# Two sweeps over pairs of nodes in a four-layer graph network: the second sweep's buffers, its tail and the symmetric scores rebuilt, and a fourth store buffer in the first sweep

### Which function is being tuned?

```python
D = jnp.abs(x[:, :, None, :] - x[:, None, :, :])       # (32, 256, 256, 128)
h = jnp.einsum('bijc,oc->bijo', D, W1) + b1            # 64 channels
m = jnp.mean(h, axis=(0, 1, 2))                        # over all graphs and pairs
v = jnp.mean((h - m) ** 2, axis=(0, 1, 2))
h = (h - m) / jnp.sqrt(v + EPS) * g1 + be1
h = _leaky(h)                                          # max(h, 0.01 h)
s = jnp.einsum('bijo,uo->biju', h, W2)[..., 0] + b2[0]
s = jnp.where(A_init > 0, s, NEG)
A = jax.nn.softmax(s, axis=-1)
y = jnp.einsum('bij,bjc->bic', A, x)
y = y @ Wg.T + bg
y = _leaky(batch_norm(y) * gg + beg)                   # statistics over all graphs
out = jnp.concatenate([x, y], axis=2) @ Wt.T + bt
```

### Which lines change?

In the first sweep the kept products go to four outgoing buffers instead of three, and the order in which steps use them changes.

In the second sweep there are 13 load buffers instead of ten, six rectified buffers instead of four, and three buffers each for the made differences and for their mapped products instead of two. The room comes from `YG`: `y` of each graph is written over the graph's features in `XR`, and the residual, which was loaded graph by graph into `XR` from GpSimd's queue, is loaded as one 4 MB transfer into `YG` after the last score. Step 9 is no longer rectified and reduced with two weights but mapped on ScalarE, made leaky on VectorE and reduced with one. Symmetric scores were made by four products with the identity and four of the transposed operand, summed in PSUM; now there are four transposes, and VectorE adds the graph's own blocks of `U` after the mask in three additions. The pieces of the tail move to later steps. A few constants are built later, and some semaphores are shared.

```diff
--- before.py
+++ after.py
@@ -38,25 +38,25 @@
 MADE = len(MADE_AT)
-STORE_SLOT = (0, 1, 2, 0, 1, 2, 0, 1, 2, 0, 1, 2, 1)
-STORE_SLOTS = 3
+STORE_SLOT = (0, 1, 2, 3, 0, 1, 2, 3, 0, 1, 2, 3, 2)
+STORE_SLOTS = 4
 COPY_ON_DVE = (1, 9)
...
-LOAD_SLOTS = 10
-RECT_SLOTS = 4
+LOAD_SLOTS = 13
+RECT_SLOTS = 6
 RECT_ON_DVE = (0, 2, 5, 7, 10, 11)
-RECT_ON_ACT = (1, 4, 6, 9, 12, 15)
-LEAKY_KEPT = 14
+RECT_ON_ACT = (1, 4, 6, 12, 15)
+LEAKY_KEPT = (9, 14)
 RECT_AT = tuple(sorted(RECT_ON_DVE + RECT_ON_ACT))
-RECT_LEAD = 3
+RECT_LEAD = 4
 DIFF_LEAD, ABS_LEAD, PAIR_LEAD, AFFINE_LEAD, LEAKY_LEAD = 10, 7, 5, 3, 2
...
-S_OUT_AT, EXP_AT, YG_OUT_AT = 1, 14, 8
-FULL_AT, TR_AT, YG_AT = 10, 1, 6
-MASK_AT, NORM_AT, TRC_AT, BY_AT = 12, 0, 4, 10
-MASK_LOAD_AT = 8
+S_OUT_AT, EXP_AT, YG_OUT_AT = 1, 0, 10
+FULL_AT, TR_AT, YG_AT = 12, 3, 8
+MASK_AT, NORM_AT, TRC_AT, BY_AT = 14, 2, 6, 12
+MASK_LOAD_AT = 12
@@ -165,10 +165,11 @@
         SPARE = MN[:, :].bitcast(F32)
-        MD = [ARENA[:, 2 * i * CHUNK:2 * (i + 1) * CHUNK] for i in range(2)]
-        MADE_OUT = [unit(4 + i) for i in range(2)]
-        K = [unit(6 + i) for i in range(6)] + [SPARE[:, i * CHUNK:(i + 1) * CHUNK] for i in range(4)]
-        RECT = [SPARE[:, (4 + i) * CHUNK:(5 + i) * CHUNK] for i in range(RECT_SLOTS)]
+        AFTER = [YG[:, i * CHUNK:(i + 1) * CHUNK] for i in range(8)]
+        MD = [ARENA[:, 2 * i * CHUNK:2 * (i + 1) * CHUNK] for i in range(2)] + [YG[:, 0:2 * CHUNK]]
+        MADE_OUT = [unit(4), unit(5), AFTER[2]]
+        K = [unit(6 + i) for i in range(6)] + [SPARE[:, i * CHUNK:(i + 1) * CHUNK] for i in range(7)]
+        RECT = [SPARE[:, 7 * CHUNK:8 * CHUNK]] + AFTER[3:8]
@@ -362,15 +362,16 @@
             alike = loads_of_slot(at)
-            eng.wait_ge(back_b[at % LOAD_SLOTS], (pair * len(alike) + alike.index(at) + 1) * 16)
+            eng.wait_ge(back_b[at % LOAD_SLOTS], (pair * len(alike) + (alike.index(at) + 1 + B * STORE_SLOT.count(at % LOAD_SLOTS))) * 16)
...
-            r = RECT_AT.index(k) - RECT_SLOTS
-            if r >= 0:
-                eng.wait_ge(score_b, b * STEPS + RECT_AT[r] + 1)
+            r = RECT_AT.index(k)
+            if r >= RECT_SLOTS:
+                eng.wait_ge(score_b, b * STEPS + RECT_AT[r - RECT_SLOTS] + 1)
             elif has(b - 1):
-                eng.wait_ge(score_b, (b - 1) * STEPS + RECT_AT[r] + 1)
+                before = max(i for i in range(len(RECT_AT)) if i % RECT_SLOTS == r)
+                eng.wait_ge(score_b, (b - 1) * STEPS + RECT_AT[before] + 1)
@@ -473,6 +474,7 @@
             sp.wait_ge(score_b, B * STEPS)
+            sp.dma_start(YG[:, :], resid[:, :]).then_inc(x_back, 16)
             sp.dma_start(MN[:, :], masks[:, :]).then_inc(mask_back, 16)
@@ -586,16 +583,17 @@
             def gathered(b):
...
                 pool.tensor_copy(H[:, 0, :, :].rearrange("p t f -> p (t f)"), xr(b)).then_inc(hw_b, 1)
-
-            def load_resid(b):
-
-                pool.wait_ge(yg_b, b + 1)
-                wait(pool, x_back[b % 2], b // 2 * 16)
-                pool.dma_start(xr(b), bass.AP(resid, b * N, [[B * N, P], [1, N]])).then_inc(x_back[b % 2], 16)
@@ -608,12 +606,9 @@
-                wait(pool, full_b, b)
+                wait(pool, own_b, b)
                 pool.dma_start(U[:, :, :], skew[:, :, :].rearrange("t p j -> p t j")).then_inc(u_in, 16)
-                if b > 0:
-                    load_resid(b - 1)
             gathered(B - 1)
-            load_resid(B - 1)
@@ -755,21 +750,19 @@
                 act.wait_ge(diff_b, b * MADE + q + 1)
-                act.activation(MD[(u + q) % 2], MD[(u + q) % 2], ACT.Abs).then_inc(abs_b, 1)
+                act.activation(MD[q], MD[q], ACT.Abs).then_inc(abs_b, 1)
...
                 act.wait_ge(pair_b, b * MADE + q + 1)
-                if q >= 2:
-                    act.wait_ge(score_b, b * STEPS + MADE_AT[q - 2] + 1)
-                elif has(b - 1):
-                    act.wait_ge(score_b, (b - 1) * STEPS + MADE_AT[q - 2] + 1)
-                act.activation(MADE_OUT[(u + q) % 2], PW[(u + q) % 2], ACT.Identity, bias=SHIFT1, scale=SCALE1).then_inc(affine_made, 1)
+                if has(b - 1):
+                    act.wait_ge(score_b, (b - 1) * STEPS + MADE_AT[q] + 1)
+                act.activation(MADE_OUT[q], PW[(u + q) % 2], ACT.Identity, bias=SHIFT1, scale=SCALE1).then_inc(affine_made, 1)
...
                 wait_loaded(act, pair, u, k)
-                if k == LEAKY_KEPT:
+                if k in LEAKY_KEPT:
                     act.activation(K[slot_of(u, k)], K[slot_of(u, k)], ACT.Identity, bias=SHIFT1, scale=SCALE1).then_inc(affine_kept, 1)
@@ -784,7 +777,7 @@
                     p, v, at = after(pair, u, RECT_LEAD, k)
-                    if has(p * 2 + v) and (at in RECT_ON_ACT or at == LEAKY_KEPT):
+                    if has(p * 2 + v) and (at in RECT_ON_ACT or at in LEAKY_KEPT):
                         from_kept(p, v, at)
@@ -792,20 +785,20 @@
                     act.wait_ge(yg_b, b)
-                    act.activation(YG[:, bass.ds((b - 1) * N, N)], PS[1][:, 0:N], ACT.Identity, bias=BG).then_inc(ygs_b, 1)
-                if not has(b):
-                    return
-                if k == S_OUT_AT:
-
-                    act.wait_ge(score_b, (b + 1) * STEPS)
-                    wait(act, skewed, b * 32 + 16 if not isinstance(b, int) or b > 0 else 0)
-                    act.activation(SS[:, :], SCORE[parity], ACT.Identity, bias=C0).then_inc(s_out, 1)
-                if k == EXP_AT:
-                    act.wait_ge(max_b, b + 1)
+                    act.activation(xr(b - 1), PS[1][:, 0:N], ACT.Identity, bias=BG).then_inc(ygs_b, 1)
+                if k == EXP_AT and has(b - 1):
+                    act.wait_ge(max_b, b)
                     for t in range(T):
...
                     ins.then_inc(exp_b, 1)
+                if not has(b):
+                    return
+                if k == S_OUT_AT:
+
+                    act.wait_ge(score_b, (b + 1) * STEPS)
+                    wait(act, skewed, b * 32 + 16 if not isinstance(b, int) or b > 0 else 0)
+                    act.activation(SS[:, :], SCORE[parity], ACT.Identity, bias=C0).then_inc(s_out, 1)
             for k in range(ABS_LEAD):
@@ -1042,7 +1036,7 @@
                 wait(pe, affine_made, b * MADE + q - 1)
-                pair_matmuls(MD[(u + q) % 2], PW[(u + q) % 2]).then_inc(pair_b, 1)
+                pair_matmuls(MD[q], PW[(u + q) % 2]).then_inc(pair_b, 1)
@@ -1052,9 +1046,9 @@
                     pe.wait_ge(leaky_made, b * MADE + q + 1)
-                    terms = [(W2P, MADE_OUT[(u + q) % 2])]
-                elif k == LEAKY_KEPT:
-                    pe.wait_ge(leaky_kept, b + 1)
+                    terms = [(W2P, MADE_OUT[q])]
+                elif k in LEAKY_KEPT:
+                    pe.wait_ge(leaky_kept, b * len(LEAKY_KEPT) + LEAKY_KEPT.index(k) + 1)
                     terms = [(W2P, K[slot_of(u, k)])]
@@ -1101,12 +1095,8 @@
                     wait(pe, mask_b, b)
-                    blocks = [(U[:, 0, 0:P], U[:, 0, 0:P]), (U[:, 0, P:N], U[:, 1, P:N]),
-                              (U[:, 1, P:N], U[:, 0, P:N]), (U[:, 1, 0:P], U[:, 1, 0:P])]
-                    for i, (own, other) in enumerate(blocks):
-                        dst = PS[0][:, i * P:(i + 1) * P]
-                        pe.matmul(dst, ident[:, :], own, start=True, stop=False)
-                        ins = pe.matmul(dst, other, ident[:, :], start=False, stop=True)
+                    for i, other in enumerate((U[:, 0, 0:P], U[:, 1, P:N], U[:, 0, P:N], U[:, 1, 0:P])):
+                        ins = pe.transpose(PS[0][:, i * P:(i + 1) * P], other, ident[:, :])
                     ins.then_inc(full_b, 1)
@@ -1474,8 +1464,9 @@
             def made_differences(b, u, q):
-                wait(dve, pair_b, b * MADE + q - 1)
-                dve.tensor_tensor(pairs(MD[(u + q) % 2]), ahead(b, MADE_AT[q]), here(b, MADE_AT[q]),
+                if has(b - 1):
+                    dve.wait_ge(pair_b, (b - 1) * MADE + q + 1)
+                dve.tensor_tensor(pairs(MD[q]), ahead(b, MADE_AT[q]), here(b, MADE_AT[q]),
                                   ALU.subtract).then_inc(diff_b, 1)
@@ -1493,10 +1484,10 @@
                         dve.wait_ge(affine_made, (p * 2 + v) * MADE + MADE_AT.index(at) + 1)
-                        leaky(MADE_OUT[(v + MADE_AT.index(at)) % 2], leaky_made)
-                    if k == LEAKY_KEPT - 1:
-                        dve.wait_ge(affine_kept, pair * 2 + (u + 1))
-                        leaky(K[slot_of(u, LEAKY_KEPT)], leaky_kept)
+                        leaky(MADE_OUT[MADE_AT.index(at)], leaky_made)
+                    if k + 1 in LEAKY_KEPT:
+                        dve.wait_ge(affine_kept, (pair * 2 + u) * len(LEAKY_KEPT) + LEAKY_KEPT.index(k + 1) + 1)
+                        leaky(K[slot_of(u, k + 1)], leaky_kept)
                     p, v, at = after(pair, u, RECT_LEAD, k)
@@ -1521,7 +1512,7 @@
                     dve.wait_ge(ygs_b, b)
```

(69 more changed lines are left out.)

### Where does the old version spend its time?

How to read it: one execution, slowest core, us unless ns; L and a number is a source line. 1 busy time by engine, 2 the same in 40 slices (tenths; PEclk the granted TensorE clock), 3 DMA queues, 4 the chain that set the end, 5 groups by cost and what they waited for, 6 DMA issues and landing times.

```text
span 2823.6 us, 52799 instructions
## 1 busy us (share of the span) xinstructions
PE 2200.1 (78%) x16456; PEld 1020.5 (36%) x16456; DVE 2350.1 (83%) x3695; ACT 2269.3 (80%) x2600; POOL 1565.5 (55%) x1226
## 2 busy tenths in 40 slices
PE   3777776677777777777777777689989999998677
PEld 3666665212222111111212222134444444444466
DVE  5999997798898889889888988877777777777566
ACT  2777775789999999999999999877777777777366
POOL 4466665978988888898889888511111111111000
PEclk8999998889999999999999999999999999999689
DMA  3001000434444344444444444488887878788201
GB/s 96 25 28 34 28 21 14 177 148 165 171 163 171 162 170 165 166 168 165 170 163 171 163 171 163 185 319 290 306 308 286 326 286 320 280 295 319 97 21 39
DMA packets 157712, 488.29 MB, mean 173 GB/s; under 512 B 19024, under 2 KB 44688, under 8 KB 157392
## 3 DMA queue, kind: packets, MB, share of 16 engines
q1 hardware_dynamic: 148832, 469.82, 44.0%
q0 software_dynamic: 6224, 17.03, 1.7%
q10 hardware_dynamic: 2592, 0.66, 0.1%
HBM read 252.32 MB, written 235.13 MB: 173 GB/s over the span
## 4 chain that ended last, share of the span: by engine, by line
issue 25%; ACT 23%; PE 21%; DVE 21%; DMA 7%; POOL 2%; ACTq 1%; DVEq 1%; SPq 0%; POOLq 0%
ACT ARENA L735 12%; PE PSUM L1069 7%; ACT YG L746 6%; DVE SM L1389 5%; PE PSUM L1013 4%; DMA STATS<-skew 4%; DVE ARENA L1238 3%; ACT YG L735 3%; DMA ARENA<-kept 2%; DVE YG L1376 2%; DVE YG L1297 2%; PE PSUM L1029 2%; DVE ARENA L1376 1%; PE PSUM L1138 1%; DVE mx L1252 1%
## 5 line engine op out<-in xcount | busy, mean ns | idle before, releaser
L586 POOL TENSOR_TENSOR ARENA<-HT 128x2048 f32<-128x2048 f32 x256 | 921.6, 3627 | 85.0 <-PE PSUM L1029 84.7
L1029 PE MATMUL PSUM<-ARENA,W1T 128*64 128x512 f32 x3072 | 750.3, 620 | 274.6 <-ACT YG L746 266.6
L735 ACT ACTIVATE ARENA<-ARENA 128x2048 f32<-128x2048 f32 x384 | 729.4, 1933 | 76.0 <-DVE ARENA L1376 69.7
L1389 DVE BATCH_NORM_STATS2 SM<-PSUM 128x6 f32<-128x512 f32 x1024 | 649.4, 686 | 53.3 <-PE PSUM L1029 47.6
L1029 PEld LDWEIGHTS PSUM<-ARENA,W1T 128*64 128x64 f32 x3072 | 194.3, 138 | 812.0 <-issue 681.8
L746 ACT ACTIVATE YG<-PSUM 128x1024 f32<-128x1024 f32 x352 | 365.0, 1037 | 1.9 <-DVE SM L1389 1.7
L1029 PE MATMUL PSUM<-YG,W1T 128*64 128x512 f32 x1024 | 250.5, 616 | 62.4 <-ACT YG L746 62.4
L607 POOL DMA_DIRECT2D skew<-HT x32 | 17.7, 552 | 505.9 <-ACT HT L802 489.2
L1376 DVE TENSOR_TENSOR ARENA<-HT,PSUM 128x2048 f32<-128x2048 f32 x128 | 291.2, 2275 | 0.0
L586 POOL TENSOR_TENSOR YG<-HT 128x2048 f32<-128x2048 f32 x64 | 231.7, 3620 | 69.8 <-PE PSUM L1029 68.0
L776 ACT ACTIVATE MN<-ARENA,PC 128x1024 f32<-128x1024 f32 x144 | 164.5, 1144 | 122.5 <-DMA ARENA<-kept 67.6
(11 more groups left out here) (242 smaller groups left out, 3726.5 us busy)
## 6 DMA issues: line engine op xcount, KB each, us to landing
kept<-YG SPq DMA_DIRECT2D x416, 512.0 KB, 2.6
ARENA<-kept SPq DMA_DIRECT2D x288, 512.0 KB, 5.4
MN<-kept SPq DMA_DIRECT2D x128, 512.0 KB, 7.7
ARENA<-in_adj_dram SPq DMA_DIRECT2D x32, 256.0 KB, 2.7
STATS<-skew POOLq DMA_DIRECT2D x32, 256.0 KB, 3.3
resid<-YG SPq DMA_DIRECT2D x32, 128.0 KB, 1.7
masks<-MN SPq DMA_DIRECT2D x1, 4096.0 KB, 11.2
H<-masks SPq DMA_DIRECT2D x32, 128.0 KB, 6.1
```

The source lines that it names most:

```text
L586: pool.tensor_tensor(pairs(PD[k % RING]), ahead(b, k), here(b, k), ALU.subtract).then_inc(diff_pool, 1)
L735: act.activation(PD[k % RING], PD[k % RING], ACT.Abs).then_inc(abs_a, 1)
L1029: ins = pe.matmul(lane(phase, k)[half * MID:(half + 1) * MID, c * 512:(c + 1) * 512], W1T[:, :], split[:, 2 * c:2 * c + 2, half, :], start ...
L1389: ins = dve.bn_stats(BNS[:, k * 12 + i * 6:k * 12 + i * 6 + 6], lane(phase, k)[:, i * 512:(i + 1) * 512])
```

### How fast was the old version?

| | before |
|---|---|
| time, median of 3 runs | 2824.9 us (2824.78 to 2826.58) |
| profiled execution | 2825.43 us, span 2823.6 us |
| TensorE busy | 2200.1 us (78%) |
| VectorE busy | 2350.1 us (83%) |
| ScalarE busy | 2269.3 us (80%) |
| GpSimd busy | 1565.5 us (55%) |
| read from and written to HBM | 252.32 MB, 235.13 MB |

### What was expected?

ScalarE was taken to bound the first sweep, VectorE and DMA the second at 650 us. 2825 - 54 - 83 + 4 = 2692 us, plus 6 for reappearing waits, gave 2698, range 2655 to 2750 for 8 times in 10.

### Did it help?

The kernel now needs 2.4% less time.

| | before | after |
|---|---|---|
| time, median | 2824.84 us | 2756.26 us |
| ratio, 95% interval | | 0.9756 [0.974, 0.9773] |
| span of the profiled execution | 2823.6 us | 2757.0 us |
| first score product starts | 1845.2 us | 1838.2 us |
| last score product starts | 2628.0 us | 2555.8 us |

So the change gains 68.6 us where 127 were forecast. By the two traces everything up to the end of the first sweep is 7.0 us shorter, the second sweep 65.2 us shorter (782.8 to 717.6), and what follows it 5.6 us longer.

The account below looks back on a forecast made before the run.

Parts of the forecast that it names:

- First sweep: ScalarE limits; a fourth outgoing buffer removes the store waits and 54 us of ScalarE's waiting; 6 us allowed for reappearing waits.
- that stake: First sweep: 31 of ScalarE's waits for VectorE's late difference, about 1.8 us each, 54 us; the first, 15.2 us, excluded.
- Second sweep: From 783 us to 700, 83 less, with most but not all waits for loads and skewed scores gone.
- The mis-sized term: TensorE in the second sweep: 724 us of work less 94 for symmetric scores and 20 for step 9, about 610.
- step 9: Second sweep: one weight instead of two saves eight products, 0.61 us a graph, 20 us of TensorE's time.
- VectorE and DMA: Second sweep: the limit moves to VectorE at 648 us and the DMA engines at 650.
- The deeper buffers: Second sweep: more buffers, with a tail two steps later, take out most waits for loads and skewed scores; sweep 700 us.
- Behind the sweep: After the second sweep: the 4 MB residual load delays the last graph's skewed transfers, 4 us more.
- The strongest way to end slower: Second sweep: VectorE's longer stream delays made products and softmax 5 us a graph, about 2850 us; slower overall: 0.02.

### Why was the prediction wrong?

The kernel gained 68.6 us, where 127 were forecast. The main cause of the gain is the second sweep, 65.2 us shorter by the traces. It needs three parts of the change together: putting the load ring back from 13 to ten buffers costs 59.4 us, the transposes back to products 42.6 us, the tail's pieces back to their steps 40.3 us. These prices add up to far more than the gain, so they overlap: each was taken with the other two parts in place. What one of them alone would bring to the kernel before was not run.

The main cause of the shortfall is the first sweep: 48 us were forecast for it (54, less 6 kept back) and 7.0 came, since a copy of VectorE that GpSimd holds up took the time that the store's wait had taken. That is 41 us of the missing 58; some 18 more are missing in the second sweep and 2 behind it. The direction was right.

- **First sweep: 54 us forecast, with 6 kept back; 7.0 us measured.** The step that failed is that ScalarE's 54 us of waiting go with the store waits, because VectorE has room behind ScalarE. The store waits did go, all 83.6 us. (With four buffers the copy follows the last store from its buffer by five kept products, not by the four that were forecast, which changes nothing here.) But the next instruction of VectorE, a copy of two float32 values a partition from SBUF to SBUF, now lasts 2.75 us in the median instead of 0.16, until GpSimd's subtraction ends. The two delays lay over each other in the kernel before, the first booked as a wait for a DMA, the second not visible at all. With that copy in two pieces of one value each, the changed kernel took 2683.65 us instead of 2756.26; with the same edit and three store buffers it took 2817.36 us, a ratio of 0.9974 to the kernel before. Neither edit alone frees the per-graph wait, both together shorten the first sweep by 78 us (7.0 and 71). The Trainium skill, "SBUF — State Buffer", section "SBUF: two separate sides", says that VectorE and GpSimd share a pair of ports as an exclusive lock, held for a whole instruction, when VectorE is in a two-port mode or reads two SBUF inputs; "VectorE: DVE Perf Modes", section "Mode 2×_2P — use both read ports for one tensor", puts `tensor_copy` in SBUF among the operations that can use it. The trace agrees: the copy ends at 1095.87 us, GpSimd's instruction at 1095.84. With one value in each copy nothing is held, and with GpSimd idle the copy of two values took 0.17 us. That the ports are the cause is this reading; the hold itself, and what removes it, are shown.

- **The size of that stake was also read too small.** It was priced at 31 times 1.8 us; the single wait of 15.2 us was set aside as the first. It was one long hold of the same copy (13.6 us in the kernel before, 16.2 in the one after). It went with the others when the copy was split. In the kernel before, where the other holds lay under the store's waits, splitting the copy gained 7.5 us.

- **Second sweep: 83 us forecast, 65.2 measured.** The mis-sized term is TensorE. I forecast that 724 us of its work would fall to 610; it fell to 651. The products of the symmetric scores were charged with the sum of two groups, 56.5 and 53.6 us. These two alternate and overlap in the trace, so each group's busy time counts the overlap again. Putting these products back changed TensorE's busy time by 42 us and the kernel's time by 42.6, less than half of the 94 I took. The same holds for step 9: eight products occupy a busy interval of 0.61 us but follow each other every 0.43 us, and with two weights there again TensorE was busy for 14 us more and not 20, and the kernel took 8.4 us more (the intervals of the two overlap a little). These two make 56 of the 73 us by which TensorE's busy time fell. The waits may have a part in the rest: with the tail's pieces put back, TensorE was busy for 663 us, 12 more, with as many products.

- **VectorE and DMA: 648 and 650 us forecast, 640 and 639 measured.** Nearly right, although the three additions took 0.99 us a graph where 0.8 were reckoned. But the limit did not move to these two, as forecast: TensorE stayed the busiest. The sweep took 67 us more than TensorE's 651; I had allowed 50 over 650. That all waits would not go was right, and for the loads it is the ring's doing: with ten load buffers ScalarE and VectorE wait 97 us for loads in the sweep, with 13 never.

- **The deeper buffers as one item.** The forecast named "more buffers" without asking which. The third made buffer is worth nothing (2757.37 us without it). The ring is worth nearly all: 59.4 us of the 63.5 that both cost when taken away. The two further rectified buffers were never taken away alone.

- **Behind the sweep: 4 us longer forecast, 5.6 measured.** The traces bear out the cause: with 8 MB of residual and masks under way instead of 4 MB of masks, the last load of scores took 11.0 us instead of 3.1, and the last graph's scores were back 22.8 us after the last score product instead of 14.5 (2556.2 to 2579.0, and 2628.4 to 2642.9 before). No run loaded the residual otherwise.

- **The strongest way to end slower**, a longer stream on VectorE holding up the made products and the softmax in every graph, at about 2850 us, did not come about: VectorE is busy 640 of 718 us and is not the engine that the time follows. With the products for the symmetric scores put back, the time grew by what TensorE gained, 42 us, although VectorE lost 23.

What stays open: the ring of ten was tried with rectification four steps ahead, while the kernel before had three, so part of the 59.4 us may belong to that pairing. The lead and the number of rectified buffers were never put back alone. And in the kernel with both first-sweep edits ScalarE's magnitudes take 1986 ns in the median instead of 1927; the cause is open.

### What carries over to other kernels?

Before pricing the removal of a wait, look at the next instructions of the same engine: another engine's hold can lie under the same time and come out as busy time, so compare the minimum, median and maximum of even the smallest instructions. Never add the busy times of groups that alternate; use the spacing of their starts, or the merged busy time of a stretch. When several resources stand within a few per cent of each other, parts of a change are worth what they are worth together: putting back any one of three here took away between 59 and 87 per cent of the gain.

### What did the runs show of the hardware?

A 128x2 float32 copy from SBUF to SBUF on VectorE is held while GpSimd subtracts two SBUF operands. In the graphs that were read it ended within 0.03 us of a subtraction's end; it took 2.75 us in the median, and 0.17 us with GpSimd idle. Where GpSimd's instructions followed each other without a gap, it was held through the rest of one and four more, 16.2 us. 128x1 copies in the same place took 0.14 us, also while a subtraction ran (at 1092.66 us, inside two back to back from 1088.18 to 1095.39), and 128x1 copies elsewhere in the same sweep 0.153 to 0.155 us in all 32 cases. The Trainium skill's sections named above give the lock; neither names the case of one value a partition, nor that a row of instructions can keep the other engine out for several of them.

A wait of TensorE can cost more than its own length. In the kernel with ten load buffers, in one graph by the timeline:

```profile
2220.41 0.64 PE L1063 MATMUL PSUM<-YG,W2P 128*32 128x256 f32 x8
2223.47 1.08 PE L1063 MATMUL PSUM<-ARENA,W2P 128*32 128x256 f32 x8 [2.42 <-DVE ARENA L1480]
2224.49 3.68 PE L1006 MATMUL PSUM<-ARENA,W1T 128*64 128x512 f32 x8
2228.10 1.08 PE L1063 MATMUL PSUM<-ARENA,WLIN 128*32 128x256 f32 x8
...
2234.67 1.94 PE L1006 MATMUL PSUM<-ARENA,W1T 128*64 128x512 f32 x8 [1.73 <-ACT ARENA L753]
```

Behind 2.42 us of idle time the eight pair products took 3.68 us where the next group of the same kind, at 2234.67 us, took 1.94. The granted clock shows why: 0.50 in this stretch, the level of 1.2 GHz, where it was 1.00, 2.4 GHz, from 2215.0 to 2220.4 us, and 1.00 again from 2229.9 us.

```profile
2223.40:2228.10 4.70, 4.63 (x17) 0.98 (x17) 3.25 (x4) 1.15 (x1) 0.00 (x0) 0.50 0.70 245
```

Not every wait does this: that next group stands behind 1.73 us of idle time. Over the whole second sweep of that kernel (1835 to 2614 us) the granted clock was 0.95, in the changed kernel 0.99, and TensorE's busy time 678 and 651 us for the same number of matmul records. So I estimate that some 27 of the 59 us are the clock's.
